# Window attention: position bias as products of exponentials on VectorE, channel weights as 32x32 tiles

**Profile.** One profiled execution on the slowest core, in us unless ns is written; L12 is line 12 of the kernel. 1 busy time (PEld: TensorE's weight loads), 2 busy tenths in 40 slices (PEclk: granted clock), 3 DMA queues, 4 the chain that ended last, 5 costly groups with the idle time before them and its releaser, 6 DMA issues.

```text
span 1334.4 us, 54824 instructions; the slowest of 8 cores (1326.7 to 1334.4 us)
## 1 busy us (share of the span) xinstructions
PE 1211.2 (91%) x20550; PEld 784.9 (59%) x20550; DVE 1004.8 (75%) x3152; ACT 787.5 (59%) x1487; POOL 289.2 (22%) x586
## 2 busy tenths in 40 slices
PE   0089999999999999999999999999999999999774
PEld 0056666666666666666666666666666666666442
DVE  1447888888888888878888888888888788888651
ACT  0144666666666666667665666666666666666433
POOL 1101212222122212221222212221222122221102
PEclk9999999999999999999999999999999999999855
DMA  2312222222222222222222222222222222222100
GB/s 57 85 49 59 65 63 54 66 67 69 61 56 66 70 65 52 64 70 68 53 64 66 69 57 59 66 72 66 50 66 69 69 49 66 67 57 56 37 19 18
DMA packets 127126, 80.03 MB, mean 60 GB/s; under 512 B 87249, under 2 KB 110001, under 8 KB 126769
## 3 DMA queue, kind: packets, MB, share of 16 engines
q1 hardware_dynamic: 126626, 75.97, 22.4%
q10 hardware_dynamic: 240, 0.57, 0.2%
HBM read 27.25 MB, written 12.58 MB: 30 GB/s over the span
## 4 chain that ended last, share of the span: by engine, by line
PE 83%; ACT 5%; issue 4%; DMA 3%; DVE 3%; SPq 1%; DVEq 0%; ACTq 0%; POOLq 0%
PE conv_ps L1015 16%; PE conv_ps L1016 15%; PE wide_ps L1119 8%; PE conv_ps L1018 6%; PE wide_ps L1061 5%; PE conv_ps L1039 5%; PE wide_ps L1085 4%; PE conv_ps L1146 4%; PE conv_ps L1052 4%; PE wide_ps L1138 4%; PE wide_ps L1072 3%; DMA dw_all<-dw_taps 3%; ACT att_sb L436 3%; PE wide_ps L1164 3%; PE turn_ps L1099 2%
## 5 line engine op out<-in xcount | busy, mean ns | idle before, releaser
L1015 PE MATMUL conv_ps<-xa,conv_a 128*128 128x448 f16 (+2 forms) x1152 | 399.2, 347 | 4.8 <-DVE xb L878 4.3
L1016 PE MATMUL conv_ps<-xb,conv_b 128*128 128x448 f16 (+2 forms) x1152 | 397.4, 345 | 0.4 <-issue 0.4
L956 POOL TENSOR_SCALAR xn<-xp,ln_r,ln_nb 128x96 f32<-128x96 f32 x256 | 107.6, 435 | 944.9 <-DVE ln_nb L613 944.9
L404 ACT ACTIVATE p_sp<-wide_ps 128x512 f32<-128x512 f32 x192 | 100.8, 598 | 208.5 <-PE wide_ps L1061 208.5
L1015 PEld LDWEIGHTS conv_ps<-xa,conv_a 128*128 128x128 f16 x1152 | 112.0, 97 | 110.0 <-issue 21.9
L1016 PEld LDWEIGHTS conv_ps<-xb,conv_b 128*128 128x128 f16 x1152 | 112.7, 98 | 101.5 <-issue 22.1
L956 POOL TENSOR_SCALAR xn<-x_pix,ln_r,ln_nb 128x96 f32<-128x96 f32 x256 | 106.1, 426 | 82.0 <-DVE ln_nb L613 82.0
L799 DVE TENSOR_REDUCE z_sp<-p_sp 128x24 f32<-128x1536 f32 x64 | 111.5, 1742 | 0.0
L1052 PE MATMUL conv_ps<-mats,xn 128*96 128x128 f32 x512 | 69.7, 278 | 42.6 <-POOL xn L956 42.6
L1119 PE MATMUL wide_ps<-u_sb,aT_ch 96*96 96x64 f32 x1024 | 102.5, 255 | 3.6 <-ACT p_sp L404 1.9
L1119 PEld LDWEIGHTS wide_ps<-u_sb,aT_ch 96*96 96x96 f32 x1024 | 95.4, 170 | 17.3 <-issue 17.3
(11 more groups left out here) (115 smaller groups left out, 2306.6 us busy)
## 6 DMA issues: line engine op xcount, KB each, us to landing
xp<-x_pix SPq DMA_DIRECT2D x64, 192.0 KB, 4.1
kx<-kn SPq DMA_DIRECT2D x384, 32.0 KB, 2.0
xc<-x_chan SPq DMA_DIRECT2D x64, 192.0 KB, 2.8
out<-o_sb SPq DMA_DIRECT2D x64, 192.0 KB, 2.8
v_sb<-qv_sb SPq DMA_DIRECT2D x64, 64.0 KB
v_sb<-v_sb SPq DMA_DIRECT2D x256, 16.0 KB
v_sb<-kv_sb SPq DMA_DIRECT2D x64, 64.0 KB
xr<-xa SPq DMA_DIRECT2D x128, 28.0 KB, 1.9
```

Of the source, the lines that this page charges most:

```text
L404: nc.scalar.activation(p_sp[:, s % 2, r, :, :, :].rearrange("p w a n -> p (w a n)"), wide_ps[:, r, :], ACT.Exp).then_inc(done["p_sp"], 1)
L956: nc.gpsimd.tensor_scalar(xn[i - 1][:, j, :], src(j), ln_r[:, i - 1, j:j + 1], ln_nb[:, i - 1, j:j + 1], ALU.mult, ALU.add).then_inc(done[ ...
L1015: mm(dst, conv_a[:, dy + 1, cols(dx)], shifted(xa), start=(k == 0), stop=False)
L1016: mm(dst, conv_b[:, dy + 1, cols(dx)], shifted(xb), start=False, stop=False)
```

**Starting point.**

| | before |
|---|---|
| time, median of 3 runs | 1336.24 us (1334.92 to 1369.39) |
| profiled execution, its own time | 1336.09 us |
| its span, slowest core | 1334.4 us |
| PE busy, matmuls | 1211.2 us (91%) |
| DVE busy | 1004.8 us (75%) |
| ACT busy | 787.5 us (59%) |
| POOL busy | 289.2 us (22%) |
| PE share of the chain that ended last | 83% |

**Task.**

```python
q = q / clip(norm(q)); k = k / clip(norm(k))
attn_ch = einsum('bhcn,bhdn->bhcd', q, k) * temperature
attn_sp = einsum('bhcn,bhcm->bhnm', q, k)
attn_sp = attn_sp + bias[None]
attn_ch = softmax(attn_ch, axis=-1)
attn_sp = softmax(attn_sp, axis=-1)
out = einsum('bhcd,bhdn->bhcn', attn_ch, v)
out = einsum('bhcn,bhnm->bhcm', out, attn_sp)
...
out = einsum('oi,bihw->bohw', proj_w, out) + proj_b[None, :, None, None]
```

**Change tried.** The bias matmuls go. VectorE multiplies the exponentials of the scores by the exponentials of the position bias, `rel_exp`, made once, in three products per slot; the row sums come after them. The channel weights keep only their 32x32 blocks (a pair of heads each; `aT_ch` is 32 wide), made by one transpose instead of three, and are multiplied as three 32x32 tiles per window into `conv_ps[2]`. They stand directly ahead of the next block's scores. ScalarE copies `att_sb` before the exponentials, and x2q before xa; VectorE's order is changed as below.

```diff
+        rel_exp = sb("rel_exp", [128, HEADS, NP])
...
-        aT_ch = sb("aT_ch", [C, 2, NW, C])
+        aT_ch = sb("aT_ch", [C, 2, NW, PC])
...
                 if live(m):
                     weighted_v(m)
+                if live(m):
+                    attended(m)
                 if live(s):
                     spatial_exps(s)
                 if live(s):
                     channel_exp(s)
+                if live(g):
+                    eight_bits(g, 2)
...
+                if b == 1:
+                    act.wait_ge(s_shift, 3)
+                    nc.scalar.activation(rel_exp[:, :, :], rel_shift[:, :, :], ACT.Exp).then_inc(s_rel16, 1)
...
+            def position_bias(s, r):
+
+                if s == 0 and r == 0:
+                    dve.wait_ge(s_rel16, 1)
+                if live(s):
+                    dve.wait_ge(done["p_sp"], s * PAIRS + r + 1)
+                weights = p_sp[:, s % 2, r, :, :, :].rearrange("p w a n -> p w (a n)")
+                table = rel_exp[:, 2 * r:2 * r + 2, :].rearrange("p a n -> p (a n)")
+                nc.vector.tensor_tensor(weights, weights,
+                                        table.unsqueeze(1).to_broadcast([128, NW // 2, 2 * NP]),
+                                        ALU.mult).then_inc(done["pb"], 1)
+
             def spatial_sums(s):
 
-                after(dve, "p_sp", s, PAIRS)
+                after(dve, "pb", s, PAIRS)
...
                 after(dve, "a_ch", s)
-                for r in range(PAIRS):
-                    ch = slice(r * PC, (r + 1) * PC)
-                    nc.vector.transpose(aT_ch[ch, s % 2, :, ch], a_ch[ch, :, :]).then_inc(done["aT_ch"], 1)
+                nc.vector.transpose(aT_ch[:, s % 2, :, :].rearrange("p w c -> p (w c)"),
+                                    a_ch[:, :, :].rearrange("p w d -> p (w d)")).then_inc(done["aT_ch"], 1)
...
                 if live(n):
                     norm_k(n)
+                if live(s):
+                    position_bias(s, 0)
...
                 if live(s):
+                    position_bias(s, 1)
+                if live(m):
+                    add_input(m)
+                if live(s):
+                    position_bias(s, 2)
                     channel_weights(s)
+                if live(g):
+                    hidden_bias(g)
+                if live(s):
                     spatial_sums(s)
-                if live(m):
-                    add_input(m)
-                if live(g):
-                    hidden_bias(g)
-                if live(s):
                     turn_weights(s)
...
-            def biases(s):
-
-                if s == 0:
-                    pe.wait_ge(s_rel16, 1)
-                for r in range(PAIRS):
-                    mm(wide_ps[:, r, :].rearrange("p (w n) -> p w n", n=2 * NP),
-                       fold16[:, :, :].rearrange("p h n -> p (h n)"),
-                       rel_both[:, 2 * r:2 * r + 2, :].rearrange("p a n -> p (a n)").unsqueeze(1)
-                       .to_broadcast([128, NW // 2, 2 * NP]), start=True, stop=False)
...
                 after(pe, "u1", s - 1)
-                biases(s)
+                if live(s - 1):
+                    weigh_channels(s - 1)
                 parted(pe, s)
                 after(pe, "qn", s)
                 scores(s)
...
-                after(pe, "aT_ch", m, PAIRS)
+                after(pe, "aT_ch", m)
+                if live(m + 3):
+                    after(pe, "v2", m + 3)
+                else:
+                    after(pe, "xs2", m - 1)
                 for i in range(NW):
                     w = i % (NW // 2) * 2 + i // (NW // 2)
-                    last = mm(wide_ps[0:C, 1, w * NP:(w + 1) * NP], aT_ch[:, m % 2, i, :],
-                              u_sb[:, i * NP:(i + 1) * NP], start=True, stop=True)
+                    for r in range(PAIRS):
+                        ch = slice(r * PC, (r + 1) * PC)
+                        last = mm(conv_ps[2][ch, w * NP:(w + 1) * NP], aT_ch[ch, m % 2, i, :],
+                                  u_sb[ch, i * NP:(i + 1) * NP], start=True, stop=True)
                 last.then_inc(done["attps"], 1)
```

More of the change, by code:

```diff
@@ L101, in metaformer_block_kernel @@
         rel_shift = sb("rel_shift", [128, HEADS, NP])
-        rel_hi = sb("rel_hi", [128, HEADS, NP], FP16)
-        rel_both = sb("rel_both", [128, HEADS, NP], FP16)
-        fold16 = sb("fold16", [128, 2, NP], FP16)
+        rel_exp = sb("rel_exp", [128, HEADS, NP])
         rel_bias = rel_rows[:, :, :].rearrange("p r (a b) -> p r a b", b=SIDE)[:, :, ::-1, WS - 1::-1]
@@ L178, in metaformer_block_kernel @@
                  "tq tk qT kT sp p_sp z_sp rz_sp gps g_ch gm_ch gs_ch "
-                 "e_ch z_ch rz_ch a_ch aT_ch vps vn ups u0 u1 attps att_sb yps x1 x2ps x2q hps h16 hb16 hq fps f16 "
+                 "pb e_ch z_ch rz_ch a_ch aT_ch vps vn ups u0 u1 attps att_sb yps x1 x2ps x2q hps h16 hb16 hq fps f16 "
                  "fb16 out xps1 xh_hi xh_lo xT2 xs2").split()
@@ L256, in last_units @@
             return *units(t)[3:], (t - 2 if t > LAST_SLOTS[0] else -1)
-        FILLS = 6
+        FILLS = 5
         PREPS = 6
@@ L435, in attended @@
                 after(act, "attps", m)
-                nc.scalar.activation(att_sb[:, :], wide_ps[0:C, 1, :], ACT.Copy).then_inc(done["att_sb"], 1)
+                nc.scalar.activation(att_sb[:, :], conv_ps[2][0:C, :], ACT.Copy).then_inc(done["att_sb"], 1)
             def eight_bits(g, bank):
@@ L499, in _ @@
                            .then_inc(s_bias, 16)
-                if live(g):
-                    eight_bits(g, 2)
-                if live(m):
-                    attended(m)
                 if live(n):
@@ L704, in setup_between @@
                     last.then_inc(s_shift, 1)
[L705 to L712, removed]
                     nc.vector.tensor_copy(b1_q[:, :], b1_col, saturate=False)
@@ L880, in _ @@
                 if live(s):
-                    channel_weights(s)
-                    spatial_sums(s)
+                    position_bias(s, 1)
                 if live(m):
                     add_input(m)
+                if live(s):
+                    position_bias(s, 2)
+                    channel_weights(s)
                 if live(g):
@@ L887, in _ @@
                 if live(s):
+                    spatial_sums(s)
                     turn_weights(s)
@@ L929, in _ @@
                     channel_weights(s)
+                    for r in range(PAIRS):
+                        position_bias(s, r)
                     spatial_sums(s)
@@ L947, in _ @@
             fills = ((b_scaled[:, :, :], 0.0), (eps[:, 0, :], 1e-6), (eps[:, 1, :], 1e-5),
-                     (xr[0:3 * E, :, :], 0.0), (kx[:, :, :, :, :], 0.0), (aT_ch[:, :, :, :], 0.0))
+                     (xr[0:3 * E, :, :], 0.0), (kx[:, :, :, :, :], 0.0))
             for i, (dst, value) in enumerate(fills):
@@ L1062, in scores @@
                                   kx[ch, s % 2, w, :, :].rearrange("p a n -> p (a n)"),
-                                  start=False, stop=(w >= NW - 2))
+                                  start=True, stop=True)
                         if w == NW - 1:
                             last.then_inc(done["sp"], 1)
-            def biases(s):
-                if s == 0:
-                    pe.wait_ge(s_rel16, 1)
-                for r in range(PAIRS):
-                    mm(wide_ps[:, r, :].rearrange("p (w n) -> p w n", n=2 * NP),
-                       fold16[:, :, :].rearrange("p h n -> p (h n)"),
-                       rel_both[:, 2 * r:2 * r + 2, :].rearrange("p a n -> p (a n)").unsqueeze(1)
-                       .to_broadcast([128, NW // 2, 2 * NP]), start=True, stop=False)
             def weigh_v(m):
@@ L1111, in weigh_channels @@
             def weigh_channels(m):
-                if live(m + 1):
-                    pe.wait_ge(done["p_sp"], (m + 1) * PAIRS + 2)
                 after(pe, "u1", m)
-                after(pe, "aT_ch", m, PAIRS)
+                after(pe, "aT_ch", m)
[3 more added lines that the diff above has]
+                    after(pe, "xs2", m - 1)
                 for i in range(NW):
                     w = i % (NW // 2) * 2 + i // (NW // 2)
-                    last = mm(wide_ps[0:C, 1, w * NP:(w + 1) * NP], aT_ch[:, m % 2, i, :],
-                              u_sb[:, i * NP:(i + 1) * NP], start=True, stop=True)
+                    for r in range(PAIRS):
+                        ch = slice(r * PC, (r + 1) * PC)
+                        last = mm(conv_ps[2][ch, w * NP:(w + 1) * NP], aT_ch[ch, m % 2, i, :],
+                                  u_sb[ch, i * NP:(i + 1) * NP], start=True, stop=True)
                 last.then_inc(done["attps"], 1)
@@ L1125, in turn_normalised @@
                 after(pe, "xn2", g, NQ)
-                after(pe, "v2", g + 4)
+                if bank == 2:
+                    after(pe, "v2", g + 4)
+                    after(pe, "att_sb", g + 1)
                 if bank == 1:
@@ L1133, in hidden_layer @@
```

(5 more changed lines are left out.)

**Estimate beforehand.** TensorE was taken to bind (18.75 us a block), then VectorE's ring of about 17.8 us, just above TensorE's 17.5. At 17.9 to 18.0 us, 0.8 us less times 64 takes about 50 us off 1336: 1286 us, range 1262 to 1314.

**Outcome.** Change in run time: +1.1%.

The changed kernel takes 1351.03 us (median of 4 runs) where the kernel before takes 1335.90 us: a ratio of 1.0108, with a 95% interval of 1.0092 to 1.0124. The changed kernel is slower, by about 1.1%, where a gain of 50 us was forecast.

The account below looks back on a forecast made before the run.

Parts of the forecast that it names:

- TensorE sets the time before the change: Mid-run, kernel before: TensorE, busy 195.75 of 200 us against VectorE's 162.19, was said to set the block's about 18.75 us.
- The bias matmuls free 0.74 us: On TensorE: removing the three bias matmuls, which hold it from 711.29 to 712.03, was to save 0.74 us per block.
- The tiles take 0.9 us instead of 1.38: Channel weights on TensorE: 48 passes of 64 columns estimated at 0.9 us instead of 1.38, saving near 0.5 us.
- A short wait ahead of the hidden layer goes, and TensorE alone could reach 17.5 us: On TensorE: 1.2 us per block saved plus a short wait gone, so TensorE alone could reach about 17.5 us.
- VectorE's work rises from 15.3 to 16.2 us a block: On VectorE: three products add 1.8 us, two dropped transposes remove 0.9 us; busy time from about 15.3 to 16.2 us.
- Busy time plus 1.5 us of latencies gives VectorE a ring of 17.8 us, and so 17.9 to 18.0 us a block: VectorE's 16.2 us plus latencies (norms, pixel copy, dependent small steps) was to make a second ring just above TensorE.
- The waits for the projection can be filled: On VectorE: waits for the projection, 14.8 us in 32 blocks, were said to be fillable with other work.
- VectorE sends the layer-norm variance later, and ScalarE waits for it: VectorE to ScalarE: the later variance was to keep ScalarE from emptying the k convolution ahead of it; no separate size.
- Slower only if the passes don't overlap: Strongest rival, on TensorE: 32x32 passes cost about 50 ns each, 2.4 us, giving about 1350 us; slower by over 2%: 0.03.

**Why the prediction was wrong.**

The forecast was 1286 us (1262 to 1314); the changed kernel takes 1351.03 us, and the one before 1335.90 us.

**Main cause.** The work taken from TensorE was not what set the end any more once a little of it had gone. What binds instead is a ring: a chain of work through three engines that leads from one instruction back to the same instruction of the next block. It is only 0.15 us a block shorter than the 18.62 us that TensorE sets in the kernel before. It runs from the second heads of `u_sb` on VectorE (its instruction that completes `u_sb`) over TensorE's scores, ScalarE's exponentials and x2q, TensorE's hidden layer and projection to VectorE's addition of the input and hidden bias, and from there over ScalarE's quantised hidden values and pixel copy, VectorE's statistics and the work behind them in its order, and the logarithm and exponential of the norms on ScalarE to the next second heads. ScalarE's squares of k are no part of it: in the changed kernel they end 0.60 us before VectorE reads them. The stretch from the hidden bias back to the second heads takes 9.20 us, and the change shortens nothing in it. In the other part the addition of the input comes 0.72 us earlier, but the third product (0.60 us) and the channel weights (0.34 us) now stand between it and the hidden bias. An undisturbed block takes 18.69 us where it took 18.62. The ring explains why the forecast gain did not come; of the loss it explains about a third, as told at the end of this section.

The number that shows it: in the kernel before, one additional VectorE product of 0.6 us between the addition of the input and the hidden bias costs 2.05% (1365.84 us, interval 1.85% to 2.25%), and the same product 2.4 us later, where VectorE waits 0.45 us for the pixel copy, costs nothing (1338.38 us, ratio 1.0001, 0.999 to 1.0011). In the changed kernel without the three products (1304.64 us, the position bias left out), moving the channel weights alone ahead of the addition of the input brings 1289.98 us. No run moved the channel weights, or the third product, in the whole change.

Point by point:

- *TensorE sets the time before the change.* Right as far as it went: it was busy for 195.75 of 200 us. What would bind next was looked for in VectorE's work alone. The additional product lengthens the block by 0.45 us and not by 0.60, so the next limit was 0.15 us away.
- *The bias matmuls free 0.74 us.* Right: they are gone from the timeline, and the scores start where the tiles end.
- *The tiles take 0.9 us instead of 1.38.* Nearly: they take 1.02 us, so 0.36 us are saved and not 0.5. They overlap; the feared 50 ns for each of 48 passes, 2.4 us, didn't come.
- *A short wait ahead of the hidden layer goes, and TensorE alone could reach 17.5 us.* Wrong. The 0.17 us wait was replaced by one of 0.37 us for x2q, whose copy stands behind the exponentials on ScalarE, and the exponentials come after tiles and scores. The tiles also start 0.47 us after `u_sb` is ready (718.12 to 718.59; the profile has TensorE idle for 0.31 us of it), where the bias matmuls started 0.14 us after it (389.87 to 390.01). And the 17.5 us were too low: with the products left out and the channel weights moved, TensorE is busy for 17.34 us of a block and waits 0.56 us, and the block takes 17.90.
- *VectorE's work rises from 15.3 to 16.2 us a block.* Right: 170.33 of 200 us are 15.9 us in 18.7, and 16.15 us in one undisturbed block.
- *Busy time plus 1.5 us of latencies gives VectorE a ring of 17.8 us, and so 17.9 to 18.0 us a block.* This is the step that failed (its terms, 16.2 and 1.5, add to 17.7). In the undisturbed block VectorE's waits and gaps are 2.5 us of the 18.69 and not 1.5. Adding up one engine's work and its longer waits does not find a ring that runs through three. With the tiles and the new orders but bias matmuls in place of products, VectorE is busy for only 151.03 of 200 us, and the block is 18.83 us, the time 1350.63 us. Removing 1.8 us of products shortens the block by 0.60 us, since one of three stood in the ring.
- *The waits for the projection can be filled.* They were: from 14.8 us in 32 blocks to 3.8 in 31. But the channel weights, which stood ahead of the addition of the input before the change, were put behind it.
- *VectorE sends the layer-norm variance later, and ScalarE waits for it.* Not a limit of its own: ScalarE starts the logarithm of the variance 4.51 us after the hidden bias both before the change (398.39 to 402.90) and after it (726.86 to 731.37).
- *Slower only if the passes don't overlap.* The strongest way to the other side was named wrongly; that its time, 1350 us, is also the measured one is luck, as the passes overlap.

The page "Perfetto Trace Analysis" of the Trainium skill says, under "Identifying the Most-Contended Engine", that the engine with the highest occupancy is to be optimised first. Here that was TensorE, busy for 195.75 of 200 us. Read as a forecast, with all the busy time that TensorE lost taken for the gain, it would bring 59 us, an estimate from the profiled 1211.2 and 1151.8 us. The runs here don't bear this out: the kernel became 15 us longer.

The undisturbed block explains about 4 of the 12.5 us between the two profiled spans (64 blocks of 0.06 to 0.07 us). The rest is in blocks that are longer than the undisturbed one: over 58 blocks of the slowest core they add 13.0 us before and 22.8 us after, and as a mean of the eight cores 11.6 and 17.3. In the longest of them TensorE stands still for up to 1.5 us with "issue" as the reason. In the kernel before with the additional product, whose TensorE work is the same, they add 14.2 us as a mean of the cores with the product in the ring and 11.1 us with it outside. These are single profiles, and neither what stops TensorE there nor the larger number of its instructions (22406 matmuls after 20550) was tried by itself. So the cause of this part of the loss stays open.

**What to carry to other kernels.**

Take the busiest engine's removed time for no more than an upper bound of the gain: here 59 us went, and even with the products left out and the channel weights moved the kernel gained 46. Before forecasting, follow one block from an instruction back to the same instruction of the next block over all engines, and write down how much shorter that ring is than the busy engine's work: here 0.15 us of 18.6. In in-order streams the place of an operation can decide its price: put work that nothing in the ring needs ahead of the instruction that waits, not between it and the instruction that others wait for.

**What the runs showed of the hardware.**

A small VectorE instruction can take several times as long as its size asks for while one GpSimd instruction runs. The product that makes `qk_r` (96x16) took 1.18 us from 389.79 in the kernel before, and 0.16 us in the block at 718.04 of the changed one; `qn` (96x512) took 1.13 us from 719.04 after the change, and 0.68 us from 391.80 before it. The timelines of VectorE and GpSimd, the kernel before first, then the changed one:

```profile
389.79 1.18 DVE L639 SCALAR_TENSOR_TENSOR qk_r<-qk_tb,qk_y 96x16 f32<-96x16 f32 x1
```

```profile
389.78 1.15 POOL L964 TENSOR_TENSOR o_sb<-x,fb 96x512 f32<-96x512 f32 x1
```

```profile
718.70 0.42 DVE L735 TENSOR_REDUCE gm_ch<-g_ch 96x8 f32<-96x256 f32 x1
719.04 1.13 DVE L645 TENSOR_TENSOR qn<-qv_sb,qk_r 96x512 f32<-96x512 f32 x1
```

```profile
718.48 1.15 POOL L975 TENSOR_TENSOR o_sb<-x,fb 96x512 f32<-96x512 f32 x1
```

GpSimd's addition ends at 719.63, and `qn`, with two inputs in SBUF, ends 0.54 us later. `gm_ch` at 718.70, with one input, runs beside the same addition and isn't slowed (0.42 us, as without it). The page "SBUF — State Buffer" of the Trainium skill, section "Who interferes with whom", says that a VectorE instruction with two SBUF inputs contends with a GpSimd instruction that reads SBUF, and that the order of issue decides which of the two is held up. For GpSimd's addition the trace agrees that they contend. For its other instructions it shows little: `qk_r`, with two SBUF inputs, took 0.16 us at 718.04 while GpSimd normalised pixels (`xn<-x_pix`, from 716.83 to 718.51), and in the two traces no `qk_r` that ran wholly inside such an instruction took more than 0.27 us. Nor do the starts settle the order: a `qk_r` that started 0.16 us before the addition (910.14 against 910.30 in the changed kernel) took 1.34 us. A row that shows such a duration is no price of the work itself.

The other surprise was that 48 tile passes of 64 columns take 1.02 us and 48 score passes of 128 columns 1.05 us (from one start to the next): a pass of half the columns was hardly cheaper here. The score passes use six places of the array in turn, the tiles three. No run separated the two.
